# Convolution, attention and experts on eight cores: low halves on GpSimd, a 128-row bias matmul, one more image in the moments, and a new order

## The chip, the cores and the metric

The kernel runs on all 8 cores of one Trainium2 chip, one program on each. Each core has TensorE (PE; its weight loads are listed as PEld), VectorE (DVE), ScalarE (ACT), GpSimd (POOL) and SyncE (SP), which issues the transfers. The metric is the device time of the slowest core in microseconds; lower is better.

## The reference

x is 32 images of 128 channels, 28 x 28 pixels. Three parts follow one another.

1. A binary residual block: the signs of x are convolved (3 x 3) with the signs of w1, normalised per channel over the whole batch (mean and variance over all 32 images), and the signs of that convolved with the signs of w2. x is added as a residual, the sum is again normalised per channel over the batch and clipped to -1..1.
2. Per image, with its 784 pixels as tokens: layer norm, additive attention in a band of 32 tokens (tanh of query plus key, a weighted sum over 32 units, softmax, weighted values), added to the tokens.
3. Layer norm, a router over 8 experts (top 2, softmax weights), and for every token and expert gelu(x w1 + b1) w2 + b2, weighed by the router and added to the tokens.

## The kernel before

Every core convolves all 32 images, since the batch statistics need them, and does parts 2 and 3 for its own four images alone. Images go in pairs through the convolutions: one matmul carries both images of a pair, scaled apart, and the "high" image is rounded out of the result by ScalarE, the "low" one is what remains. For the second normalisation the mean and variance of each image come either from VectorE's statistics operation (two halves of an image each, `half_moments`) or from a running sum (`accum_out`) on VectorE and a sum of squares on ScalarE (`residual_squares`, the helper at L759). At the end of the second convolution all these entries meet in one aggregate, and the scale and shift of the normalisation follow (`affine`).

The attention works in two batches of half an image for each of the four images: b is the batch, j the image. `batch_norm` and `clip` make the tokens of a half; `turn_windows` transposes and centres them on TensorE; `square_windows` (ScalarE), `window_sum` and `window_var` (VectorE) and `window_rstd` (GpSimd, a power) make their layer norm, `normalise` applies it. `spread_rstd` on TensorE needs the rstd of all four images, and `keep_rstd`, `scale_queries` and `scale_keys` need `spread_rstd`. Then eight times per batch: `add` (VectorE, or GpSimd for 2 and 5), `tanh` (ScalarE), `score` (TensorE). `keep_scores` and `turn_scores` lead to the softmax (`band`, `band_max`, `subtract_max`, `exp`, `sum`, `inverse`, `divide`), `widen` (GpSimd), `turn_probs`, `keep_probs`, `weigh_values`, `add_values`.

The experts work on eight chains of 392 tokens: chain n is batch n // 4, image n % 4. `turn_t1`, `square_t1`, `t1_sum`, `t1_var`, `t1_rstd` (GpSimd), `t1_normalise`, `turn_x2`, `high_x2`, `low_x2` make the normalised tokens as two f16 halves; `logits`, `logit_sum`, `top`, `top_index`, `gap`, `gate`, `chosen`, `tilt`, `weights`, `copy_weights`, `turn_weights` and `keep_weights` make the router's weights. SyncE writes these to memory and reads them back spread over 128 partitions (`spread_weights`, three buffers). Then for each expert e: `up` (three f16 passes), `gelu` (ScalarE), `weigh` (VectorE: hidden times spread weight, both in SBUF), `down` into one accumulator bank. Before the first `down` of a chain a matmul adds the bias: b2 as a stack of three times eight rows (`b2hl`), times the router's weights (`cTh`). For 18 of the 64 products `down` is three f16 passes instead of one f32 matmul (two passes): `high_product` (ScalarE) rounds the weighed product to f16, and `low_product` (VectorE) makes the rest. `hidden` has 6 buffers, `weighed` 4, the split halves 2.

The order of the steps in parts 2 and 3 is one list, `ORDER`. Each engine walks through it and issues the steps that are its own; waits on semaphores do the rest. An engine works strictly in the order of the list, so a step that has to wait holds up all that stand behind it on that engine, and steps of different engines may run in another order than they are listed.

Of the kernel before, what the change touches and what calls it, by code (L numbers as in the profile page):

```python
# [67 lines left out]
EDGE = 8  # L68
# [39 lines left out]
    window_rstd 0 2, clip 0 1, batch_norm 0 1, batch_norm 0 2, batch_norm 0 3, clip 0 2, clip 0 3, turn_windows
    0 1, turn_windows 0 2, window_sum 0 0, window_sum 0 1, turn_windows 0 3, window_var 0 0, window_var 0 1,
    window_sum 0 2, window_sum 0 3, high_w1 0 0, window_var 0 2, window_var 0 3, normalise 0 0, normalise 0 1,  # L110
    normalise 0 2, clip 1 0, normalise 0 3, clip 1 1, clip 1 2, clip 1 3, square_windows 0 0, square_windows 0
    1, scale_queries 0 0, window_rstd 0 3, scale_keys 0 0, add 0 0, queries 0 0, add 0 1, add 0 2, add 0 3,
    low_w1 0 0, add 0 4, keys 0 0, spread_rstd 0 0, turn_windows 1 0, turn_windows 1 1, square_windows 0 2,
    window_sum 1 0, add 0 5, square_windows 0 3, batch_norm 1 0, batch_norm 1 1, batch_norm 1 2, batch_norm 1 3,
    add 0 6, window_sum 1 1, add 0 7, window_var 1 0, window_rstd 1 0, window_var 1 1, window_sum 1 2,
    window_sum 1 3, window_rstd 1 1, keep_rstd 0 0, window_var 1 2, turn_windows 1 2, turn_windows 1 3,
    window_rstd 1 2, score 0 0, normalise 1 0, normalise 1 1, window_var 1 3, normalise 1 2, band 0 0, band 0 1,
    queries 1 0, band_max 0 0, window_rstd 1 3, band_max 0 1, put_queries 0 0, subtract_max 0 0, subtract_max 0
    1, score 0 1, square_windows 1 0, square_windows 1 1, score 0 2, score 0 3, keep_warm 0 0, square_windows 1
    2, band 0 2, score 0 4, score 0 5, sum 0 0, band_max 0 2, score 0 6, score 0 7, widen 0 0, inverse 0 0,  # L120
    turn_scores 0 0, low_w2 0 0, subtract_max 0 2, divide 0 0, scale_queries 1 0, scale_keys 1 0, tanh 0 0, tanh
    0 1, tanh 0 2, sum 0 1, add 1 0, keys 1 0, spread_rstd 1 0, add 1 1, turn_probs 0 0, band 0 3, add_values 0
    0, keep_warm 0 1, weigh_values 0 0, tanh 0 3, band_max 0 3, tanh 0 4, add 1 2, add 1 3, add 1 4, score 1 0,
    tanh 0 5, turn_t1 0 0, square_windows 1 3, score 1 1, router_halves 0 0, tanh 0 6, tanh 0 7, inverse 0 1,
    high_w2 0 0, keep_scores 0 0, score 1 2, t1_sum 0 0, add 1 5, score 1 3, score 1 4, score 1 5, normalise 1
    3, t1_var 0 0, divide 0 1, add 1 6, t1_normalise 0 0, add 1 7, turn_x2 0 0, low_x2 0 0, exp 0 0, exp 0 1,
    turn_probs 0 1, keep_rstd 1 0, put_queries 1 0, score 1 6, keep_probs 0 0, exp 0 2, residual 0 0, tanh 1 0,
    tanh 1 1, logits 0 0, logit_sum 0 0, t1_rstd 0 0, tanh 1 2, square_t1 0 0, subtract_max 0 3, tanh 1 3, up 0
    0, top 0 0, tanh 1 4, weigh_values 0 1, gap 0 0, sum 0 2, tanh 1 5, tanh 1 6, high_x2 0 0, top_index 0 0,
    add_values 0 1, score 1 7, keep_probs 0 1, chosen 0 0, inverse 0 2, tilt 0 0, turn_t1 0 1, weights 0 0, sum  # L130
    0 3, round_weights 0 0, rest_weights 0 0, inverse 0 3, divide 0 2, divide 0 3, turn_weights 0 0, t1_sum 0 1,
    up 0 1, up 0 2, t1_var 0 1, tanh 1 7, exp 0 3, band 1 0, gate 0 0, t1_normalise 0 1, band_max 1 0,
    turn_scores 1 0, up 0 3, subtract_max 1 0, gelu 0 0, low_x2 0 1, copy_weights 0 0, turn_probs 0 2, turn_x2 0
    1, widen 0 1, widen 0 2, residual 0 1, logit_sum 0 1, up 0 4, up 0 5, top 0 1, gap 0 1, top_index 0 1,
    t1_rstd 0 1, add_values 0 2, chosen 0 1, keep_scores 1 0, tilt 0 1, weights 0 1, square_t1 0 1, low_t1 0 2,
    round_weights 0 1, logits 0 1, weigh_values 0 2, weigh 0 0, weigh 0 1, weigh 0 2, up 0 6, up 0 7, t1_sum 0
    2, rest_weights 0 1, t1_var 0 2, keep_weights 0 0, gelu 0 1, gelu 0 2, gelu 0 3, weigh 0 3, keep_probs 0 2,
    turn_t1 0 2, sum 1 0, t1_normalise 0 2, high_x2 0 1, weigh 0 4, weigh 0 5, weigh 0 6, low_x2 0 2, residual 0
    2, gelu 0 4, weigh 0 7, gelu 0 5, exp 1 0, logit_sum 0 2, inverse 1 0, down 0 0, down 0 1, down 0 2,
    turn_weights 0 1, gate 0 1, top 0 2, high_t1 0 2, copy_weights 0 1, down 0 3, add_values 0 3, widen 0 3, up  # L140
    1 0, up 1 1, top_index 0 2, turn_x2 0 2, divide 1 0, turn_probs 0 3, down 0 4, down 0 5, square_t1 0 2, gelu
    0 6, gelu 0 7, logits 0 2, t1_rstd 0 2, t1_rstd 0 3, keep_weights 0 1, high_x2 0 2, gelu 1 0, keep_probs 0
    3, gelu 1 1, gelu 1 2, high_t1 0 3, gap 0 2, chosen 0 2, weigh_values 0 3, up 1 2, up 1 3, low_t1 0 3, down
    0 6, down 0 7, turn_t1 0 3, tilt 0 2, gelu 1 3, up 1 4, up 1 5, down 1 0, up 1 6, up 1 7, gate 0 2,
    square_t1 0 3, gelu 1 4, finish 0 0, weights 0 2, round_weights 0 2, gelu 1 5, gelu 1 6, weigh 1 0, weigh 1
    1, copy_weights 0 2, weigh 1 2, down 1 1, turn_weights 0 2, gelu 1 7, up 2 0, up 2 1, keep_weights 0 2, down
    1 2, rest_weights 0 2, down 1 3, widen 1 0, t1_sum 0 3, weigh 1 3, t1_var 0 3, weigh 1 4, weigh 1 5, turn_x2
    0 3, t1_normalise 0 3, weigh 1 6, low_x2 0 3, residual 0 3, weigh 1 7, logit_sum 0 3, high_x2 0 3, top 0 3,
    keep_probs 1 0, gelu 2 0, add_values 1 0, gelu 2 1, high_t1 1 0, top_index 0 3, gate 0 3, down 1 4,
    turn_probs 1 0, gap 0 3, gelu 2 2, down 1 5, chosen 0 3, low_t1 1 0, logits 0 3, weigh_values 1 0, tilt 0 3,  # L150
    down 1 6, down 1 7, finish 1 0, weights 0 3, weigh 2 0, gelu 2 3, up 2 2, up 2 3, square_t1 1 0, turn_t1 1
# [1437 lines left out]
```

## Time and profile before

| | before |
|---|---|
| median of 3 runs | 288.49 us (287.87 to 288.78) |
| profiled execution | 287.23 us, span of its slowest core 285.5 us |
| spans of the eight cores | 282.2 to 285.5 us |
| PE busy | 258.2 us, 90% |
| DVE busy | 243.8 us, 85% |
| ACT busy | 209.6 us, 73% |
| POOL busy | 58.4 us, 20% |

The profile is of one execution, on its slowest core, core 4; times are counted from the start of the span. Busy is the time in which an engine has an instruction under way. Matmuls are pipelined: a row's time is one matmul's own, and the next may start before it ends, so the distance of starts tells how fast they go. "Idle before" is the time in which the engine stood still ahead of an instruction, and the name behind it is what ended that. The first 69 us are the first convolution, the second ends about 131 us, the attention's first steps follow, and from about 192 us the experts take most of the time.

### The profile page before, as it was taken

What the parts mean: (1) busy time and instruction counts of PE and PEld (TensorE: products, weight loads), DVE (VectorE), ACT (ScalarE), POOL (GpSimd) and SP (SyncE); (2) the same over time, 40 slices, a digit from 0 to 9 for tenths busy, and PEclk for the clock granted to TensorE, in tenths of its full rate; (3) what the DMA queues carried; (4) which work ended last, traced back from release to release, by engine and by line L of the source; (5) the groups of instructions that cost most, each with busy time, mean ns of one, the idle gap of its engine ahead of it and who ended that gap; (6) DMA issues with size and microseconds to landing.
All of it is one profiled execution on the core that took longest, in us unless ns stands there. A gap on an engine that the chain in (4) does not pass through costs nothing.

```text
span 285.5 us, 5090 instructions; the slowest of 8 cores (282.2 to 285.5 us)
## 1 busy us (share of the span) xinstructions
PE 258.2 (90%) x1681; PEld 149.9 (53%) x1681; DVE 243.8 (85%) x609; ACT 209.6 (73%) x388; POOL 58.4 (20%) x75
## 2 busy tenths in 40 slices
PE   5799999997999999987669596979999999999995
PEld 2455555564555555545433251645665666665552
DVE  1489999998799999876999899887989889898785
ACT  1349999892579999998699589975647775776752
POOL 8300000005000000001575586311061210200000
PEclk9999999999999999999999999997999999999999
DMA  6999999200000000000000000071506346073470
GB/s 160 295 323 319 330 325 311 63 2 0 0 0 5 0 2 0 0 2 2 0 3 0 2 0 0 5 171 55 227 5 252 84 175 239 19 254 107 153 282 28
DMA packets 12202, 30.00 MB, mean 105 GB/s; under 512 B 2216, under 2 KB 6032, under 8 KB 12176
## 3 DMA queue, kind: packets, MB, share of 16 engines
q1 hardware_dynamic: 12176, 29.69, 31.9%
q8 instruction: 13, 0.21, 0.3%
q14 instruction: 13, 0.11, 0.1%
HBM read 27.98 MB, written 1.71 MB: 104 GB/s over the span
## 4 chain that ended last, share of the span: by engine, by line
PE 60%; DVE 15%; ACT 10%; DMA 7%; issue 6%; POOL 2%; SPq 0%; DVEq 0%; ACTq 0%; POOLq 0%
PE psX L1558 12%; PE psA L1347 8%; PE psW L1347 6%; PE psF L1347 6%; PE psX L1347 6%; DMA arena<-in_x_dram 4%; DVE arena L532 4%; ACT arena L862 4%; DMA arena<-token_weights 2%; ACT arena L759 2%; PE psA L1533 2%; PE psX L1533 2%; PE psX L1535 2%; PE psX L1534 2%; PE psA L1534 2%
## 5 line engine op out<-in xcount | busy, mean ns | idle before, releaser
L759 ACT ACTIVATE arena<-arena 128x784 bf16<-128x784 f32 (+1 forms) x52 | 44.0, 847 | 0.4
L1289 DVE TENSOR_TENSOR arena<-arena 128x392 f32<-128x392 f32 x64 | 35.5, 586 | 5.2 <-PE psX L1558 2.7
L1558 PE MATMUL psX<-arena,w2f 128*128 128x392 f32 x92 | 39.2, 525 | 0.8 <-DVE arena L1289 0.7
L755 ACT ACTIVATE arena<-arena 128x784 f16<-128x784 f32 (+1 forms) x34 | 27.5, 810 | 0.4
L1347 PE MATMUL psW<-arena 128*128 128x392 f16 x144 | 25.8, 333 | 1.8 <-DVE arena L972 1.8
L1347 PE MATMUL psA<-arena 128*128 128x392 f16 x144 | 25.8, 332 | 1.6 <-DVE arena L972 1.6
L1347 PE MATMUL psX<-arena 128*128 128x392 f16 x144 | 25.8, 332 | 0.1
L1347 PE MATMUL psF<-arena 128*128 128x392 f16 x144 | 25.8, 332 | 0.0
L862 ACT ACTIVATE arena<-arena,bh 128x1568 f32<-128x1568 f32 x16 | 24.6, 1593 | 1.4 <-DVE arena L532 1.4
L675 POOL TENSOR_TENSOR bnv<-bnv,neg_half 128x1 f32<-128x1 f32 x2 | 1.2, 576 | 115.1 <-DVE bnv L1047 115.1
L930 ACT ACTIVATE arena<-psA,rwT 128x392 f32<-128x392 f32 x32 | 18.6, 580 | 4.0 <-PE psA L1535 3.7
L930 ACT ACTIVATE arena<-psX,rwT 128x392 f32<-128x392 f32 x32 | 18.6, 581 | 3.7 <-PE psX L1535 3.5
L730 POOL TENSOR_TENSOR arena<-arena,neg_half 98x4 f32<-98x4 f32 x8 | 9.5, 1194 | 55.8 <-DVE arena L1227 55.7
L1347 PEld LDWEIGHTS psW<-arena 128*128 128x128 f16 x144 | 13.9, 97 | 12.4 <-DVE arena L972 2.2
L1347 PEld LDWEIGHTS psA<-arena 128*128 128x128 f16 x144 | 13.9, 97 | 12.5 <-issue 1.8
L1558 PEld LDWEIGHTS psX<-arena,w2f 128*128 128x128 f32 x92 | 16.2, 196 | 7.1 <-issue 2.6
L1347 PEld LDWEIGHTS psX<-arena 128*128 128x128 f16 x144 | 13.9, 97 | 10.8 <-DVE arena L972 0.5
L1347 PEld LDWEIGHTS psF<-arena 128*128 128x128 f16 x144 | 14.0, 97 | 10.4
L1446 PE MATMUL psF<-arena,wa 128*32 128x392 f32 x128 | 13.4, 503 | 6.4 <-ACT arena L862 6.3
L972 DVE TENSOR_TENSOR arena<-arena 128x784 f16<-128x784 f16 x31 | 17.7, 572 | 0.6
L1084 DVE SCALAR_TENSOR_TENSOR arena<-arena 128x784 f32<-128x784 f32 x16 | 15.5, 970 | 1.0 <-ACT arena L749 1.0
L749 ACT ACTIVATE arena<-psA 128x784 f32<-128x784 f32 x8 | 6.6, 824 | 12.5 <-PE psA L1347 12.0
(228 smaller groups left out, 603.9 us busy)
## 6 DMA issues: line engine op xcount, KB each, us to landing
arena<-token_weights SPq DMA_DIRECT2D x16, 784.0 KB, 6.7
arena<-in_x_dram SPq DMA_DIRECT2D x15, 784.0 KB, 18.7
out_dram<-arena SPq DMA_DIRECT2D x7, 196.0 KB, 7.7
arena<-in_L_conv_w_dram SPq DMA_DIRECT2D x2, 576.0 KB, 11.8
w1f<-in_L_ffn_w_dram SPq DMA_DIRECT2D x1, 512.0 KB, 17.6
...
```

Source lines behind the costliest of these rows:

```text
L532: return e.tensor_tensor(o_, q_, k_, ALU.add)
L755: a_.activation(halves_of(conv1[:, 2 * g + 1, :])[:, h0:h1], halves_of(rounded[:, g % 2, :])[:, h0:h1], ACT.Copy, bias=-ROUND_EVEN, accum_ ...
L759: return a_.activation(squares, v, ACT.Square, accum_out=sums[:, 1, n:n + 1])
L862: a_.activation(v, v, ACT.Tanh, bias=bh4[:, 0:1]).then_inc(s_tanh, 1)
L930: a_.activation(hidden[:, v % HIDDEN_RING, :], up[v % 2][:, 0:HALF], ACT.Gelu, bias=rwT[:, 1, j:j + 1], scale=1.0 / W_SCALE).then_inc(s_ge ...
L972: v_.tensor_tensor(img(pads[:, n % PAD_RING, :])[:, 1:1 + SIDE, 1:1 + SIDE], rows_of(bits[:, g % 2, 0:T]), rows_of(bits[:, g % 2, T:]), AL ...
L1084: v_.scalar_tensor_tensor(xres[:, n, :], rounded[:, g % 2, :], ROUND_EVEN, xres[:, n, :], ALU.subtract, ALU.add, accum_out=sums[:, 0, at:a ...
L1289: v_.tensor_tensor(weighed[:, v % WEIGHED_RING, :], hidden[:, v % HIDDEN_RING, :], spread[:, b % SPREAD_RING, j * HALF:(j + 1) * HALF], AL ...
L1347: ins = mm(dst[:, b, 0:HALF], cw[:, c, k * P:(k + 1) * P], pad[:, b * ROWS + k // 3:b * ROWS + k // 3 + ROWS, k % 3:k % 3 + SIDE], start=( ...
L1446: ins = mm(psF[COLS * c:COLS * (c + 1), 0, 0:HALF], w_, h[:, (BLOCKS * b + j) % RING, at_:at_ + HALF], start=(j == 0), stop=(j == BLOCKS - 1))
L1533: mm(dst, w1hl[:, 0, j, :], high, start=True, stop=False)
L1558: mm(acc[:, 0:HALF], w2f[:, j, :], weighed[:, v % WEIGHED_RING, :], start=False, stop=(j == EXPERTS - 1)).then_inc(s_down, 1)
```

## The change

Five things, the last of which is the order.

- `low_product` goes from VectorE to GpSimd: the same subtraction, f32 minus f16 into f16, 128 x 392, 18 times.
- `b2hl` and `cTh` get 128 rows instead of 24; the rest is zero, by two memsets on GpSimd (one at the start, one with the memsets ahead of the attention, which also widens what `s_stats` stands for: TensorE's first `turn_windows` and ScalarE's first write of `cTh` wait for it). The bias matmul has 128 rows then.
- The low image of pair 13 gets its moments from two `half_moments` on VectorE, behind `high_residual` of pair 14, instead of a running sum and ScalarE's `residual_squares`. The aggregate has 6 + 29 entries instead of 4 + 30.
- `ORDER` is another permutation of the same 718 steps.
- POOL_ALL counts one memset more.

On ScalarE the new order has, among other things, `scale_w1`, `batch_norm` 0 1, 0 3, 1 0, 1 1, 1 2, `square_windows` 0 0, `batch_norm` 1 3, `square_windows` 0 1 to 0 3, 1 0, `high_w1`, `square_windows` 1 1, `keep_rstd` 0 0, `put_queries` 0 0, `square_windows` 1 2, 1 3, then `tanh` 0 0 to 0 7, `keep_scores` 0 0, `scale_w2`, `high_w2`, `exp` 0 0, 0 1, `keep_rstd` 1 0, `exp` 0 2, 0 3, `put_queries` 1 0, `keep_probs` 0 0, 0 1, then the second run of `tanh`, and `gelu` 0 0, `gate` 0 0, `gelu` 0 1 ahead of `copy_weights` 0 0. Before, `scale_w2` stood second, `high_w1` behind `batch_norm` 0 3 and ahead of the squares, `batch_norm` 1 0 to 1 3 behind `square_windows` 0 3, and `keep_probs` 0 1 and `exp` 0 3 around the end of the second run of `tanh`. On GpSimd `router_halves` moves from behind `add` 1 2 to behind the first `window_rstd`. On TensorE `turn_windows` 1 0, 1 1 and `keys` stand between `queries` 0 0 and `spread_rstd` 0 0, the two `keep_warm` runs stand ahead of `score` 0 0 and of `score` 0 4, and `turn_t1` 0 2 behind `down` 0 1. The core of the diff (of the order, the head of the list alone):

```diff
-    scale_w1 0 0, window_rstd 0 0, window_rstd 0 1, turn_windows 0 0, batch_norm 0 0, scale_w2 0 0, clip 0 0,
...
+    scale_w1 0 0, turn_windows 0 0, batch_norm 0 0, batch_norm 0 1, window_rstd 0 0, router_halves 0 0,
+    turn_windows 0 1, turn_windows 0 2, turn_windows 0 3, clip 0 0, clip 0 1, batch_norm 0 2, clip 0 2,
+    batch_norm 0 3, batch_norm 1 0, clip 0 3, clip 1 0, clip 1 1, batch_norm 1 1, batch_norm 1 2, window_sum 0
...
-POOL_WA, POOL_PADS, POOL_IDENT, POOL_ALL = 1, 2, 6, 21
+POOL_WA, POOL_PADS, POOL_IDENT, POOL_ALL = 1, 2, 6, 22
...
-        b2hl = sb("b2hl", [STACK, P], F16)
+        b2hl = sb("b2hl", [P, P], F16)
...
-        halves1, halves2 = 2 * (PAIRS - len(LOW_SUMMED)), 4
-        summed1, summed2 = PAIRS + len(LOW_SUMMED), IMAGES - 2
+        halves1, halves2 = 2 * (PAIRS - len(LOW_SUMMED)), 6
+        summed1, summed2 = PAIRS + len(LOW_SUMMED), IMAGES - 3
...
-        cTh, at = shared(arena, at, [STACK, 2, HALF], F16)
+        cTh, at = shared(arena, at, [P, 2, HALF], F16)
...
-            return g if high else LAST + g
+            return g if high else LAST + g - (g == LAST - 1)
...
+            link(g_.memset(b2hl[:, :], 0.0))
...
-            g_.tensor_tensor(b2hl[:, :], b2low[:, :], b2f[:, :], ALU.add).then_inc(s_fwok, 1)
+            g_.tensor_tensor(b2hl[0:STACK, :], b2low[:, :], b2f[:, :], ALU.add).then_inc(s_fwok, 1)
...
-                      k4[:, 0:KPAD], k4[:, KPAD + HALF:], sc[:, 0:EDGE], sc[:, EDGE + HALF:]):
+                      k4[:, 0:KPAD], k4[:, KPAD + HALF:], sc[:, 0:EDGE], sc[:, EDGE + HALF:], cTh[:, :, :]):
                 ins = g_.memset(v, 0.0)
             ins.then_inc(s_stats, 1)
...
+                if name == "low_product":
+                    v = EXPERTS * b + j
+                    k, high, low = split_at(v)
+                    pool.wait_ge(s_ph, k + 1)
+                    g_.tensor_tensor(low, weighed[:, v % WEIGHED_RING, :], high, ALU.subtract).then_inc(s_pl, 1)
...
-            residual_squares(LAST - 2, 0)
...
-                    a_.activation(cTh[:, n % 2, :], first_bank(n)[0:STACK, 0:HALF], ACT.Copy).then_inc(s_cTh, 1)
+                    if n == 0:
+                        act.wait_ge(s_stats, 1)
+                    a_.activation(cTh[0:STACK, n % 2, :], first_bank(n)[0:STACK, 0:HALF], ACT.Copy).then_inc(s_cTh, 1)
...
-                                        accum_out=sums[:, 0, at:at + 1] if 0 < g < LAST else None).then_inc(s_resid[0], h1 - h0)
+                                        accum_out=sums[:, 0, at:at + 1] if g not in (0, LAST - 2, LAST) else None).then_inc(s_resid[0], h1 - h0)
...
+                if g == LAST - 1:
+                    for side in range(2):
+                        half_moments(s_resid[0], 2 * LAST - 2, xres[:, 2 * (LAST - 2), :], side)
...
-                if name == "low_product":
-                    v = EXPERTS * b + j
-                    k, high, low = split_at(v)
-                    dve.wait_ge(s_ph, k + 1)
-                    v_.tensor_tensor(low, weighed[:, v % WEIGHED_RING, :], high, ALU.subtract).then_inc(s_pl, 1)
```

## Rows read from the trace of the kernel before

**Rows 1.** Two of the eight cores: span and mean granted TensorE clock.

```profile
core 0: 282.2 us, clock 1.000
...
core 2: 285.4 us, clock 0.982
```

**Rows 2.** Windows by stage: length, then each engine's busy time, clock, DMA share.

```profile
216.00:228.00 12.00, 11.99 (x80) 7.40 (x79) 10.41 (x46) 9.42 (x20) 2.52 (x2) 1.00 0.40 129
```

**Rows 3.** Waits of TensorE, 196.5 to 282.5 us: in total, times, longest.

```profile
PE psW L1492 <- issue: 0.2, 1, 0.2
```

**Rows 4.** The chain that ended last, 181 to 200 us: start, length, what.

```profile
185.39 6.71 DMA arena<-token_weights
```

**Rows 5.** Timeline of the second convolution's end, VectorE and ScalarE: start, length.

```profile
123.86 0.97 DVE L1092 SCALAR_TENSOR_TENSOR arena<-psF,arena 128x784 f32<-128x784 f32 x1 [1.51 <-PE psF L1356]
126.68 0.56 DVE L990 BATCH_NORM_STATS2 stats<-arena 128x6 f32<-128x392 f32 x1
128.31 0.86 ACT L759 ACTIVATE arena<-arena 128x784 bf16<-128x784 f32 x1
129.29 0.20 DVE L1041 TENSOR_TENSOR stats<-sums,stats 128x30 f32<-128x30 f32 x1 [1.39 <-ACT arena L759]
```

**Rows 6.** Timeline of TensorE around one chain's bias matmul (L1544).

```profile
205.84 0.33 PE L1534 MATMUL psX<-arena,w1hl 128*128 128x392 f16 x1
...
206.01 0.33 PE L1535 MATMUL psX<-arena,w1hl 128*128 128x392 f16 x1
...
206.27 0.33 PE L1544 MATMUL psX<-arena,b2hl 24*128 24x392 f16 x1
...
206.53 0.93 PE L1558 MATMUL psX<-arena,w2f 128*128 128x392 f32 x2
...
208.29 0.82 PE L1558 MATMUL psX<-arena,w2f 128*128 128x392 f32 x2
```

**Rows 7.** Lines of GpSimd and VectorE: busy us, mean ns, idle before.

```profile
L632 POOL MEMSET arena<- 128x2700 f16 x1 | 2.3, 2347 | 0.1
L703 POOL TENSOR_TENSOR w1hl<-w1f,w1hl 128x1024 f16<-128x1024 f32 x1 | 2.2, 2155 | 0.0
L700 POOL TENSOR_TENSOR rwhl<-rws,rwhl 128x8 f16<-128x8 f32 x1 | 0.2, 205 | 0.1
...
L1289 DVE TENSOR_TENSOR arena<-arena 128x392 f32<-128x392 f32 x64 | 35.5, 586 | 5.2 <-PE psX L1558 2.7 <-DMA arena<-token_weights 1.8 <-ACT arena L930 0.5
L1295 DVE TENSOR_TENSOR arena<-arena 128x392 f16<-128x392 f32 x18 | 10.0, 560 | 1.3 <-ACT arena L924 1.1
```

**Rows 8.** Timeline of the first window stage, ScalarE and GpSimd.

```profile
131.71 1.36 ACT L842 ACTIVATE arena<-arena,bnv 128x416 f32<-128x416 f32 x2 [0.57 <-DVE bnv L1122]
133.93 1.30 ACT L849 ACTIVATE arena<-psA 128x512 f32<-128x512 f32 x2
136.11 3.98 POOL L709 TENSOR_TENSOR arena<-arena,neg_half 128x4 f32<-128x4 f32 x4 [4.60 <-DVE arena L1161]
```

**Rows 9.** Timeline of GpSimd and VectorE at 213 us.

```profile
213.32 1.29 POOL L721 TENSOR_TENSOR arena<-arena,band 112x512 f32<-112x512 f32 x1 [1.16 <-PE psW L1468]
213.63 1.41 DVE L1289 TENSOR_TENSOR arena<-arena 128x392 f32<-128x392 f32 x1
```

**Rows 10.** Timeline of VectorE, 156 to 164 us.

```profile
156.75 0.69 DVE L1164 TENSOR_TENSOR arena<-psA,arena 128x512 f32<-128x512 f32 x1
...
160.07 0.49 DVE L1193 TENSOR_TENSOR arena<-psF,edges 112x128 f32<-112x128 f32 x2 [0.77 <-PE psF L1456]
...
163.73 2.03 DVE L532 TENSOR_TENSOR arena<-psX,arena 128x1792 f32<-128x1792 f32 x1
```

**Rows 11.** Timeline of TensorE ahead of the first weigh.

```profile
191.31 0.23 PE L1492 MATMUL psW<-centre,arena 128*98 128x128 f16 x1 [0.91 <-DVE arena L1219]
```

**Rows 12.** Window of core 2, 160 to 170 us: the clock is the third number from the end.

```profile
160.00:170.00 10.00, 7.25 (x70) 4.55 (x70) 8.05 (x19) 5.47 (x9) 6.94 (x5) 0.83 0.01 2
```

**Rows 13.** Timeline of TensorE, 159 to 165 us.

```profile
163.93 0.60 PE L1468 MATMUL psW<-ident,arena 112*128 112x112 f32 x4 [2.38 <-POOL arena L721]
```

More of the change, by code:

```diff
@@ L106 @@
 ORDER = """
-    scale_w1 0 0, window_rstd 0 0, window_rstd 0 1, turn_windows 0 0, batch_norm 0 0, scale_w2 0 0, clip 0 0,
[L108 to L151, printed above, removed]
@@ new lines @@
+    square_windows 1 0, normalise 0 1, high_w1 0 0, normalise 0 2, keys 0 0, spread_rstd 0 0, square_windows 1
+    1, keep_rstd 0 0, turn_windows 1 2, turn_windows 1 3, window_sum 1 0, window_sum 1 1, window_rstd 0 2,
+    window_rstd 0 3, normalise 0 3, low_w1 0 0, scale_queries 0 0, scale_keys 0 0, window_rstd 1 0, put_queries
+    0 0, window_rstd 1 1, square_windows 1 2, square_windows 1 3, keep_warm 0 0, window_var 1 0, window_var 1 1,
+    add 0 0, add 0 1, tanh 0 0, tanh 0 1, add 0 2, tanh 0 2, tanh 0 3, tanh 0 4, score 0 0, score 0 1,
@@ new lines @@
+    window_sum 1 2, tanh 0 5, tanh 0 6, add 0 3, add 0 4, add 0 5, score 0 2, tanh 0 7, score 0 3, window_sum 1
+    3, keep_warm 0 1, window_rstd 1 2, score 0 4, keep_scores 0 0, window_rstd 1 3, score 0 5, add 0 6, add 0 7,
+    normalise 1 0, scale_w2 0 0, score 0 6, score 0 7, window_var 1 2, window_var 1 3, widen 0 0, widen 0 1,
+    turn_scores 0 0, normalise 1 1, normalise 1 2, high_w2 0 0, band 0 0, band 0 1, band 0 2, exp 0 0, band 0 3,
+    band_max 0 0, band_max 0 1, queries 1 0, subtract_max 0 0, keys 1 0, spread_rstd 1 0, exp 0 1, turn_probs 0
@@ new lines @@
+    0, subtract_max 0 1, band_max 0 2, keep_rstd 1 0, exp 0 2, weigh_values 0 0, sum 0 0, turn_probs 0 1,
+    band_max 0 3, exp 0 3, inverse 0 0, put_queries 1 0, turn_t1 0 0, keep_probs 0 0, keep_probs 0 1,
+    subtract_max 0 2, subtract_max 0 3, divide 0 0, sum 0 1, tanh 1 0, tanh 1 1, score 1 0, scale_queries 1 0,
+    inverse 0 1, scale_keys 1 0, normalise 1 3, square_t1 0 0, score 1 1, score 1 2, score 1 3, divide 0 1,
+    score 1 4, turn_x2 0 0, score 1 5, score 1 6, add 1 0, add_values 0 0, add 1 1, add 1 2, add 1 3, add 1 4,
@@ new lines @@
+    sum 0 2, tanh 1 2, tanh 1 3, tanh 1 4, logits 0 0, tanh 1 5, inverse 0 2, t1_sum 0 0, sum 0 3, inverse 0 3,
+    low_w2 0 0, tanh 1 6, add 1 5, up 0 0, high_x2 0 0, t1_var 0 0, weigh_values 0 1, t1_rstd 0 0, add 1 6, tanh
+    1 7, t1_normalise 0 0, up 0 1, gelu 0 0, gate 0 0, gelu 0 1, turn_t1 0 1, copy_weights 0 0, divide 0 2,
+    square_t1 0 1, add 1 7, keep_weights 0 0, low_x2 0 0, residual 0 0, turn_weights 0 0, keep_scores 1 0,
+    divide 0 3, logit_sum 0 0, top 0 0, high_x2 0 1, gelu 0 2, score 1 7, turn_scores 1 0, keep_probs 0 2, gelu
@@ new lines @@
+    down 0 0, down 0 1, turn_t1 0 2, gap 0 1, weigh 0 0, weigh 0 1, copy_weights 0 1, down 0 2, tilt 0 1, gelu 0
+    7, up 1 0, down 0 3, low_t1 0 2, weigh 0 2, weigh 0 3, turn_weights 0 1, gelu 1 0, keep_weights 0 1, weights
+    0 1, up 1 1, weigh 0 4, up 1 2, down 0 4, t1_sum 0 2, round_weights 0 1, turn_x2 0 2, gelu 1 1, gelu 1 2,
+    t1_var 0 2, rest_weights 0 1, sum 1 0, turn_probs 0 3, high_x2 0 2, inverse 1 0, t1_normalise 0 2,
+    keep_probs 0 3, weigh 0 5, weigh 0 6, weigh 0 7, up 1 3, up 1 4, gelu 1 3, logits 0 2, gate 0 2, up 1 5,
```

97 lines of the change are left out of this document (57 added, 40 removed).

## The prediction

> **What bounds the kernel now.** I read the views in this order: cores, windows by stage, the chain that ended last, then the timeline of each stage that the change touches. The cores differ by 3.2 us: core 0 needs 282.2 us at full clock, core 2 285.4 us at a mean of 0.982 [rows 1]. So part of the time, which is that of the slowest core, is clock. The windows say what the last third is: between 216 and 228 us TensorE is busy for 11.99 of 12 us, VectorE 10.41, ScalarE 9.42, GpSimd 2.52 [rows 2]. One chain (half an image through the experts) passes there per 12 us. Busy TensorE is not proof, because matmuls overlap; the starts are. The waits are better: from 196.5 us to the last matmul TensorE's list of waits holds a single one of 0.2 us [rows 3]. So the tail, from the first weigh to the end, is TensorE's: what shortens VectorE there buys nothing by itself, and what shortens TensorE or starts the tail earlier counts in full. Its start is set by the first chain's router weights: they go out to memory and come back spread, 6.71 us that stand whole on the chain of waits [rows 4]. Before that the kernel hangs on waits between engines (the rstd of all four images, the tanh, the softmax).
>
> **The second convolution's end.** ScalarE's squares run back to back, the last at 128.31, and VectorE, idle for 1.39 us, goes on at 129.29 only when it is over [rows 5]. One square less there takes 0.86 us and its read of the accumulator (together 1.0) off the path. In its place VectorE makes two statistics of 0.56 us [rows 5], pipelined about 1.0. They sit behind high_residual of pair 14, just ahead of the low residual at 123.86, in front of which VectorE idles for 1.51 us [rows 5]: hidden; without that cover they would cost 1.0 and the gain would be nothing. Term: -1.0.
>
> **The bias matmul with 128 rows.** What is left are holes too short for that list. Ordinary f16 passes start 0.17 us apart (205.84, 206.01). The bias matmul starts 0.26 later, at 206.27, and the pass behind it again 0.26 later, at 206.53. That one and its twin, an f32 pair, take 0.93 instead of the 0.82 of an ordinary pair [rows 6]. Its 24 rows thus cost some 0.3 us beyond its columns, for a weight load that isn't hidden. With 128 rows it has the shape of its neighbours. The columns stay, so I take all 0.3 away, in each of the seven chains whose bias matmul is inside TensorE's run (that of chain 0 falls into the wait for the weights): -2.1; bounds 0 and -2.1. Its price is a memset of two 24-row tiles grown to 128 rows: 784 halves by the rate of 2.35 us for 2,700 is 0.7 us of GpSimd [rows 7]. GpSimd idles 4.60 us ahead of 136.11 [rows 8], so its memsets end at 131.5 and now about 132.2; who waits is TensorE's first window transposition, whose result the square at 133.93 takes [rows 8], so it starts near 132.6. Hidden, by 0.4 us; at most +0.3 otherwise.
>
> **The low halves on GpSimd.** No row shows this instruction there. The same operation and types took 205 ns for 8 columns and 2,155 for 1,024 [rows 7]: by a line between them 0.94 us for 392, bounds 0.56 (VectorE's own) and 2.16. Eighteen make 17 us on an engine that is busy 2.5 of 12 us [rows 2]. VectorE loses 18 of 0.56 us, 10 us over the tail [rows 7], but TensorE is the bound, so I count 0. What it can cost is the port. At 213.32 GpSimd begins a two-input product of 1.29 us. The weigh issued at 213.63, both inputs in SBUF, takes 1.41 and ends 0.4 us after GpSimd: it was held [rows 9], where the mean weigh takes 0.59 [rows 7]. So each low product can hold a weigh, up to 0.85 us, and be held by one. The GPSIMD Engine Reference of the Trainium skill (section Key points) has the rule: GpSimd shares its SBUF interfaces with VectorE and contends with instructions with two SBUF inputs; the trace agrees with its 1.41 us, and by the rule applied to all 18 the sum would be that of the first rival below, by the row's chance of overlap the one I use. The 64 weighs fill 35.5 us [rows 7] of a tail of 90, so perhaps half of the 18 hit one: 18 x 0.4 = 7 us, less than the 10 given back. Weighed products run two or three experts ahead of TensorE, which hides most of it. Term: +0.4, bounds 0 and +3.
>
> **The new order, up to the first router weights.** I follow the new queues with the durations of before. (a) ScalarE now does batch_norm 1 0, 1 1 and 1 2 (0.65 each, by the two that take 1.36 from 131.71) ahead of square_windows 0 0, where high_w1 stood: instead of at 133.93 the squares start at 131.71 + 1.36 + 1.95 = 135.0, and batch_norm 1 3 follows the first. On GpSimd router_halves (three operations of 0.2 us, the size of the 8-column one of [rows 7], with waits 0.8) stands behind the first rstd; the four rstds took 3.98 us in a row [rows 8]. VectorE has normalise 0 0 ahead of window_sum 0 3. The fourth rstd ends about 1.7 us later, and for it spread_rstd, both scalings and the first add wait. (b) normalise 0 3 and the window sums of 1 0 and 1 1 now precede scale_queries: +0.3. (c) square_windows 1 3 leaves the first run of tanh: -0.4. (d) Between turned scores at 160.07 and add 1 0 at 163.73 [rows 10] VectorE now also does band 0 3, band_max 0 3, subtract_max 0 3, inverse 0 1, divide 0 1 (0.2 to 0.25 each, as the pairs at 160.07) and normalise 1 3 (0.69) [rows 10]: +1.8; the whole second run of tanh stands behind it. (e) keep_probs 0 1 and exp 0 3 leave that run, but widen 0 1 and keep_probs 0 1 now hold its first tanh, and gelu 0 1 stands before copy_weights: +0.3. Sum +3.7, bounds +1.9 (if half of it runs inside waits that are there anyway) and +4.1 (without (c)). The transfer behind is as long as before. (f) turn_t1 0 2, which ran in the wait for the weights from 191.31 on [rows 11], now follows down 0 1. Its eight f16 passes of 0.23 overlap; with their starts about a quarter apart that is +0.45. Finish, stores and the ends of queues move with the chains: 0, as TensorE's own work covers them.
>
> **The clock.** In core 2 the granted clock averages 0.83 between 160 and 170 us, so 1.2 instead of 2.4 GHz for a third of it [rows 12]; in the profiled core TensorE has idled there for 2.38 us at 163.93, waiting for the widened probabilities [rows 13]. The new order puts window transpositions into the first such hole and keep_warm passes elsewhere. Between nothing and the whole 3.2 us between cores 0 and 2 [rows 1] I take half: -1.6.
>
> **The sum** is -1.0 - 2.1 + 0.4 + 3.7 + 0.45 - 1.6 = -0.15, on a profiled execution of 287.23 us (span 285.5, 1.7 around it). The median of the runs is 288.49, 1.3 above; I put the sum on it: 288.4, no change.
>
> **Rivals.** First, slower: the port decides. Place: low products and weighs of chains 2 to 7. If all 18 hold a weigh for 0.85, VectorE gets 15 us for the 10 it lost, and its 10.4 of 12 us become 11.5 in a chain that TensorE now could do in 11.7; every unlucky order then stalls a down. Price up to +3: 291.3. It decides from 12 held weighs of 18 on, where VectorE has lost the 10 us again, if a down waits right behind them. For it: the weigh issued under a GpSimd product was held to its end. Against: TensorE's lead. Second, slower: the clock doesn't recover, since the new order leaves waits of about 2 us, before the widened probabilities above all: -1.6 falls away, 290.0. Third, faster: the queue walk is too strict, as waits overlap, and the order costs +1.9: 286.6. Fourth, faster: TensorE keeps its full clock in all cores, -1.6 more: 286.8. Fifth, the bias matmul doesn't do what it should: if the 0.1 us holes come from something else than its rows, -2.1 falls away: 290.5.
>
> **From cases to numbers.** The forecast of 288.4, with its own range of 287.6 to 289.4, gets 0.29. Port 0.17, clock lost 0.13, bias 0.05: slower 0.35. Overlapped order 0.19, full clock 0.17: faster 0.36. A measurement of this kernel can tell about 0.3%, 0.9 us, from no change. Lowest is the order at half, the clock in full and no port, 284.5; highest the port in full with the clock lost, near 293. I cut a tenth off either end: 285.4 to 291.4.
>
> **What would show it.** Right, step by step: the last square before the statistics ends 1.0 us earlier against the start of the tail of the second convolution; passes start 0.17 apart on both sides of the bias matmul; GpSimd shows 18 products of about 0.94 us, and VectorE some weighs of up to 1.4; the first GpSimd rstds end 1.7 us later after batch_norm 0 0, add 1 0 3.5 later, the first weights leave 3.7 later; from the first weigh to the last matmul it takes 1.7 us less than before in a core at full clock. The forecast is wrong if the first weights leave less than 2 us later, if TensorE waits in the tail for low halves, or if the granted clocks of the cores don't come nearer to 1.

## The result, and the profile after

The changed kernel takes 289.16 us (median of 20 runs) against 287.39 us of the kernel before in runs taken beside it on the same chips. The ratio is 1.0058, 95% interval 1.0042 to 1.0074: slower by 1.7 us. The forecast was no change (288.4), and 0.35 for slower.

The profiled execution of the changed kernel has a span of 287.1 us, in core 2. First the cores [rows 1]: span and mean granted clock.

```profile
core 0: 283.6 us, clock 1.000
core 1: 286.7 us, clock 0.993
core 2: 287.1 us, clock 0.993
core 3: 285.0 us, clock 0.993
core 4: 285.0 us, clock 0.988
...
```

Core 0 ran at full clock before and after and went from 282.2 to 283.6 us, so the program itself lost time. The clocks of the others didn't come to 1. Where it was lost is read from four points in every core: the first `batch_norm` of the attention, the moment the first chain's weights leave for memory, the first `weigh`, the last matmul. The table has every kernel of this study; columns are us, over the eight cores of the profiled execution (mean, lowest or median as headed). "Tail" is first `weigh` to the start of the last matmul.

| kernel | first batch_norm, mean | from there to the weights leaving: lowest, mean | from there to the first weigh, mean | tail, median |
|---|---|---|---|---|
| before | 131.17 | 51.82, 52.75 | 7.93 | 88.32 |
| changed | 130.11 | 54.57, 55.33 | 7.56 | 89.25 |
| x1 warm passes moved | 129.94 | 54.56, 54.58 | 7.54 | 89.26 |
| x2 low halves back on VectorE | 129.98 | 54.57, 55.33 | 7.52 | 91.97 |
| q1 changed, old order | 129.93 | 52.16, 53.29 | 7.83 | 88.84 |
| x3 before, low halves on GpSimd | 130.86 | 51.82, 52.84 | 7.95 | 90.16 |
| x4 before, new order | 131.03 | 54.59, 55.15 | 7.61 | 93.47 |
| y1 before, bias 128 rows | 131.25 | 52.16, 53.06 | 7.96 | 86.66 |
| y2 before, moments | 130.37 | 51.82, 53.36 | 7.80 | 88.29 |
| y3 y1 + y2, warm passes moved | 130.29 | 52.16, 53.68 | 7.88 | 86.37 |
| y4 before, 18 unused products | 131.19 | 51.84, 53.14 | 7.90 | 94.54 |
| z1 y1 + y2 + z3 | 130.02 | 52.16, 52.18 | 7.81 | 86.72 |
| z2 before, no low products | 131.30 | 51.82, 53.28 | 8.09 | 87.63 |
| z3 before, two holes filled | 131.09 | 51.82, 51.82 | 7.84 | 88.28 |

The lowest of the third column is a core at full clock; mean minus lowest is what the clock costs on average up to there. From before to changed the means give -1.06 for the end of the convolution, +2.75 for the order at full clock, -0.17 for the clock, -0.37 for the transfer, and the mean tail (88.54 to 89.21) +0.67: +1.82 us in the mean core, beside the +1.67 of the ratio, which goes by the slowest.

The second convolution's end [rows 5], core 2, VectorE and then ScalarE: three squares in a row instead of four, and the two new statistics in VectorE's idle time.

```profile
122.73 1.03 DVE L997 BATCH_NORM_STATS2 stats<-arena 128x6 f32<-128x392 f32 x2
124.33 0.97 DVE L1099 SCALAR_TENSOR_TENSOR arena<-psF,arena 128x784 f32<-128x784 f32 x1 [0.57 <-PE psF L1361]
...
128.72 0.20 DVE L1048 TENSOR_TENSOR stats<-sums,stats 128x29 f32<-128x29 f32 x1 [0.35 <-ACT arena L765]
```

```profile
125.67 0.84 ACT L765 ACTIVATE arena<-arena 128x784 bf16<-128x784 f32 x1
...
127.73 0.86 ACT L765 ACTIVATE arena<-arena 128x784 bf16<-128x784 f32 x1
```

The first window stage [rows 8], ScalarE and then GpSimd: the first square starts at 134.21, 3.03 us behind the first `batch_norm` there; it was 2.22. The router's halves stand between the first rstd and the other three.

```profile
131.18 3.12 ACT L847 ACTIVATE arena<-arena,bnv 128x416 f32<-128x416 f32 x5 [1.55 <-DVE bnv L1132]
134.21 0.57 ACT L854 ACTIVATE arena<-psA 128x512 f32<-128x512 f32 x1
```

```profile
130.47 1.19 POOL L692 MEMSET arena<- 128x32 f32 x9
136.18 1.02 POOL L710 TENSOR_TENSOR arena<-arena,neg_half 128x4 f32<-128x4 f32 x1 [4.52 <-DVE arena L1171]
137.17 0.25 POOL L699 TENSOR_SCALAR rws<-rwT 128x8 f32<-128x8 f32 x1
...
137.92 3.00 POOL L710 TENSOR_TENSOR arena<-arena,neg_half 128x4 f32<-128x4 f32 x3
```

The windows of 160 to 170 us [rows 12] in cores 2 and 4 (the clock is third from the end), and TensorE's hole there [rows 13]:

```profile
160.00:170.00 10.00, 7.12 (x76) 5.07 (x74) 9.57 (x25) 6.10 (x11) 5.76 (x4) 0.84 0.01 2
...
160.00:170.00 10.00, 6.83 (x62) 5.44 (x56) 8.84 (x19) 5.14 (x10) 7.63 (x4) 0.66 0.01 2
```

```profile
164.81 0.60 PE L1473 MATMUL psW<-ident,arena 112*128 112x112 f32 x4 [2.25 <-POOL arena L727]
```

Core 0 alone has 1.00 in that window; the other seven 0.66 to 0.84, where before five had 1.00 and three 0.83. A reading of 0.83 is one stretch of 3.4 us at 1.2 GHz. The stretch that four cores had near 140 us before is gone; this was core 2's:

```profile
137.00:147.00 10.00, 7.29 (x76) 6.08 (x68) 9.32 (x16) 5.86 (x11) 7.14 (x6) 0.83 0.00 1
```

The transfer of the first weights in core 2's chain [rows 4]: 6.26 instead of the 6.71 of core 4 before.

```profile
187.80 6.26 DMA arena<-token_weights
```

The tail: the window [rows 2], TensorE's waits of core 2 from 196.5 us on [rows 3], the bias matmul [rows 6], `turn_t1` [rows 11], two lines [rows 7], and one weigh beside a product on GpSimd [rows 9].

```profile
216.00:228.00 12.00, 11.72 (x80) 7.49 (x79) 10.08 (x39) 9.35 (x21) 4.66 (x5) 1.00 0.23 69
```

```profile
PE psW L1523 <- DVE arena L1289: 1.1, 2, 0.9
PE psA L1538 <- ACT arena L937: 0.5, 1, 0.5
PE psX L1549 <- DVE arena L1306: 0.4, 1, 0.4
```

```profile
207.06 0.22 PE L1497 MATMUL psW<-centre,arena 128*98 128x128 f16 x1
...
207.51 0.33 PE L1538 MATMUL psX<-arena,w1hl 128*128 128x392 f16 x1
...
207.84 0.33 PE L1540 MATMUL psX<-arena,w1hl 128*128 128x392 f16 x1
208.01 0.33 PE L1549 MATMUL psX<-arena,b2hl 128*128 128x392 f16 x1
208.17 1.48 PE L1563 MATMUL psX<-arena,w2f 128*128 128x392 f32 x4
```

```profile
L1299 DVE TENSOR_TENSOR arena<-arena 128x392 f32<-128x392 f32 x64 | 38.1, 625 | 6.9 <-DMA arena<-token_weights 3.1 <-ACT arena L937 1.9 <-PE psX L1563 0.8
L721 POOL TENSOR_TENSOR arena<-arena 128x392 f16<-128x392 f32 x18 | 17.4, 975 | 34.0 <-ACT arena L931 34.0
```

```profile
263.22 0.93 POOL L721 TENSOR_TENSOR arena<-arena 128x392 f16<-128x392 f32 x1 [1.98 <-ACT arena L931]
```

```profile
263.33 1.24 DVE L1299 TENSOR_TENSOR arena<-arena 128x392 f32<-128x392 f32 x1
```

The bias matmul starts 0.17 behind its neighbour and so does the next. But TensorE, which had waited once for 0.2 us, now waits for router weights, gelus and `finish`, and the mean weigh has grown from 586 to 625 ns.

### The profile page after: what moved, and what is told of

Read it like the earlier page. It is cut to its first block, busy times and chain, and to the rows that moved or that the text cites. A ratio compares the mean times of both kernels' runs of the same rounds, so it can differ in the third digit from the quotient of the medians.

```text
span 287.1 us, 5090 instructions; the slowest of 8 cores (283.6 to 287.1 us)
## 1 busy us (share of the span) xinstructions
PE 258.4 (90%) x1681; PEld 150.8 (53%) x1681; DVE 240.8 (84%) x592; ACT 208.0 (72%) x386; POOL 76.3 (27%) x95
## 4 chain that ended last, share of the span: by engine, by line
PE 51%; DVE 20%; ACT 11%; DMA 9%; issue 6%; POOL 1%; SPq 0%; DVEq 0%; ACTq 0%; POOLq 0%
PE psX L1563 8%; PE psA L1352 8%; PE psW L1352 6%; PE psF L1352 6%; PE psX L1352 6%; DVE arena L532 4%; DMA arena<-token_weights 4%; DMA arena<-in_x_dram 4%; ACT arena L867 4%; DVE arena L1299 2%; ACT arena L765 2%; PE psA L1538 1%; PE psA L1485 1%; PE psW L1523 1%; PE psA L1540 1%
## 5 line engine op out<-in xcount | busy, mean ns | idle before, releaser
L1299 DVE TENSOR_TENSOR arena<-arena 128x392 f32<-128x392 f32 x64 | 38.1, 625 | 6.9 <-DMA arena<-token_weights 3.1
L765 ACT ACTIVATE arena<-arena 128x784 bf16<-128x784 f32 (+1 forms) x51 | 43.2, 847 | 0.3
L1563 PE MATMUL psX<-arena,w2f 128*128 128x392 f32 x92 | 36.7, 499 | 1.6 <-DVE arena L1299 1.6
L721 POOL TENSOR_TENSOR arena<-arena 128x392 f16<-128x392 f32 x18 | 17.4, 975 | 34.0 <-ACT arena L931 34.0
L1352 PEld LDWEIGHTS psF<-arena 128*128 128x128 f16 x144 | 14.0, 97 | 10.4
L1451 PE MATMUL psF<-arena,wa 128*32 128x392 f32 x128 | 13.6, 503 | 6.4 <-ACT arena L867 6.2
```

The lines of the kernel that those rows point to most:

```text
L721: g_.tensor_tensor(low, weighed[:, v % WEIGHED_RING, :], high, ALU.subtract).then_inc(s_pl, 1)
L765: return a_.activation(squares, v, ACT.Square, accum_out=sums[:, 1, n:n + 1])
L1299: v_.tensor_tensor(weighed[:, v % WEIGHED_RING, :], hidden[:, v % HIDDEN_RING, :], spread[:, b % SPREAD_RING, j * HALF:(j + 1) * HALF], AL ...
L1352: ins = mm(dst[:, b, 0:HALF], cw[:, c, k * P:(k + 1) * P], pad[:, b * ROWS + k // 3:b * ROWS + k // 3 + ROWS, k % 3:k % 3 + SIDE], start=( ...
L1451: ins = mm(psF[COLS * c:COLS * (c + 1), 0, 0:HALF], w_, h[:, (BLOCKS * b + j) % RING, at_:at_ + HALF], start=(j == 0), stop=(j == BLOCKS - 1))
L1563: mm(acc[:, 0:HALF], w2f[:, j, :], weighed[:, v % WEIGHED_RING, :], start=False, stop=(j == EXPERTS - 1)).then_inc(s_down, 1)
```

## Experiments

All ratios are against the kernel before, taken beside each kernel on the same chip.

**The clock.** x1: in the changed kernel one step of TensorE moves, `keep_warm`, a run of unused passes that keeps TensorE busy (its own steps alone are shown).

```diff
-score 0 3, keep_warm 0 1, score 0 4 ... spread_rstd 1 0, turn_probs 0 0
+score 0 3, score 0 4 ... spread_rstd 1 0, keep_warm 0 1, turn_probs 0 0
```

> The changed kernel with one step of TensorE moved: the twelve passes of keep_warm 0 1 stand ahead of turn_probs 0 0, in the hole of 2.25 us at 162.5 us, instead of ahead of score 0 4. Everything else is as changed. Theory (clock): the failed step of the prediction is the clock; seven of eight cores ran 3.4 us or more at 1.2 GHz from 163 us on, right behind this hole. With the hole filled these windows vanish, the slowest core gains 1.3 to 1.7 us, and the time comes to 0.2 us above the kernel before, ratio 1.001 (0.998 to 1.003). Rival (the loss is in the tail): the clock windows only move or cost nothing on the path, ratio 1.005 to 1.007 as the changed kernel's 1.0058, or more if the passes hold up turn_probs.

Measured: 1.005 (1.003 to 1.0069), 288.39 us. The stretches at 163 us are gone, as core 2's window shows; two cores have one at 173 instead.

```profile
160.00:170.00 10.00, 7.30 (x80) 4.37 (x70) 10.00 (x19) 6.70 (x12) 7.66 (x4) 1.00 0.01 2
```

The weights now leave 54.58 us after the first `batch_norm` on average instead of 55.33. The theory that this recovers the loss falls: its ratio of 1.001 is outside the interval. Of the 0.75 us in the mean core 0.2 shows in the ratio (1.0058 to 1.005) and 0.8 in the medians; the intervals overlap, so the gain isn't resolved.

y3: the same move in the kernel before, with the bias and the moments of the change.

```diff
-turn_probs 0 0, keep_warm 0 1, weigh_values 0 0
+keep_warm 0 1, turn_probs 0 0, weigh_values 0 0
```

> The kernel before with the bias matmul of 128 rows, the moments of one more image, and keep_warm 0 1 one step earlier on TensorE (ahead of turn_probs 0 0, in the hole of 2.39 us); order and low products otherwise as before. Theory: -2.1 - 1.0 and up to -0.9 for the clock in the slowest core, 283.9 us, ratio 0.988 (0.985 to 0.992): the order and GpSimd's products are what made the changed kernel slow. Rival: bias and moments bring nothing without the new order, ratio 0.997 to 1.001.

Measured: 0.9972 (0.9946 to 0.9998). The expectation missed. The number is the rival's, but not its reason: `batch_norm` starts 0.9 us earlier and the tail is 86.37 instead of 88.32, so bias and moments do bring their part. The clock takes part of it back, 1.5 us up to the weights in the mean core: where the passes had been, TensorE now stood still, and four cores ran 6.8 us at 1.2 GHz from 165 us on. Core 4, 160 to 170 us and 170 to 180:

```profile
160.00:170.00 10.00, 7.84 (x72) 4.77 (x60) 9.95 (x19) 6.96 (x9) 6.98 (x6) 0.80 0.01 2
170.00:180.00 10.00, 8.05 (x57) 2.82 (x56) 9.78 (x11) 7.67 (x7) 5.32 (x3) 0.68 0.00 0
```

z3: nothing is taken away; 13 unused passes go into each of two holes of the kernel before.

```diff
+                if name == "keep_warm" and b:
+                    pe.wait_ge(s_w1, 2)
+                    warm_up(13, (psX[:, 0, :], second)[j], ident16[:, :], expert_rows)
...
-keys 0 0, spread_rstd 0 0 ... turn_probs 0 0
+keys 0 0, keep_warm 1 0, spread_rstd 0 0 ... keep_warm 1 1, turn_probs 0 0
```

> The kernel before with the 13 unused passes of TensorE in each of the two holes (ahead of spread_rstd 0 0 and of turn_probs 0 0) and nothing else. It measures the clock term by itself. Prediction's step: the clock costs the slowest core up to 3.2 us and half of it can be had, -1.6 us, ratio 0.9945 (0.989 to 0.996). Rival: the clock falls elsewhere or the slowest core is slow for other reasons (start of the tokens, transfer of the weights), ratio 0.998 to 1.001.

Measured: 0.9964 (0.9939 to 0.9988), -1.0 us. All eight cores reach the weights within 0.02 us of each other; window of core 2:

```profile
160.00:170.00 10.00, 9.50 (x97) 5.61 (x89) 9.95 (x21) 6.70 (x9) 7.10 (x7) 1.00 0.01 2
```

So all that the clock costs between 131 and 183 us is worth 1.0 us (0.3 to 1.8 by the interval), not 3.2. The slowest core is still at 285.2 us, at a clock of 1.000: its tail is 90.50, since a gelu behind a late spread of weights holds TensorE for 2.1 us; and the cores begin `batch_norm` up to 2.6 us apart (130.0 to 132.6).

**The low halves.** x3: the kernel before, low products on GpSimd, where they stand among its steps as in the changed kernel.

```diff
-                    dve.wait_ge(s_ph, k + 1)
-                    v_.tensor_tensor(low, weighed[:, v % WEIGHED_RING, :], high, ALU.subtract).then_inc(s_pl, 1)
+                    pool.wait_ge(s_ph, k + 1)
+                    g_.tensor_tensor(low, weighed[:, v % WEIGHED_RING, :], high, ALU.subtract).then_inc(s_pl, 1)
```

> The kernel before with only the 18 low products moved to GpSimd; TensorE, VectorE and ScalarE keep the order of before, GpSimd has the tail's order of the changed kernel. Theory (port): held weighs and late low halves stall TensorE by about 2 us: ratio 1.007 (1.004 to 1.010). Rival (order): TensorE's lead hides them as the prediction took it, ratio 1.000 to 1.002.

Measured: 1.0086 (1.0054 to 1.0117), +2.5 us; the tail is 1.8 longer. The prediction's small term is out. TensorE's waits, core 6 from 196.5 us on:

```profile
PE psX L1555 <- POOL arena L720: 0.9, 3, 0.5
PE psX L1558 <- DVE arena L1294: 0.5, 1, 0.5
```

The first row is a low half that GpSimd finishes late, the second a late weigh. GpSimd's queue adds a third way: the last `t1_rstd` stands behind a low product and starts 1.73 us after its input is ready, 0.08 before; TensorE's wait behind it is 0.2 us.

y4: is x3's loss the late low half (first row), or the hold of VectorE (second)? Low products stay on VectorE, and GpSimd does 18 unused ones of the same shape.

```diff
+                if name == "low_dummy":
+                    k, high, low = split_at(EXPERTS * b + j)
+                    pool.wait_ge(s_ph, k + 1)
+                    link(g_.tensor_tensor(spare[:, :], w2f[:, 0:HALF // P + 1, :].rearrange("p e c -> p (e c)")[:, 0:HALF],
+                                          w1hl[:, 0, 0:HALF // P + 1, :].rearrange("p e c -> p (e c)")[:, 0:HALF], ALU.subtract))
```

> The kernel before, order and low products on VectorE as before, and 18 more subtractions on GpSimd of the same shape and types on the weights, into a spare tile, released as the low products are (behind ScalarE's rounding); nobody waits for them. It adds unused work and changes no result. Theory (port): these hold weighs as in the run with the low products on GpSimd, VectorE comes late and TensorE stalls: ratio 1.004 to 1.009. Rival (late halves): held weighs are hidden by the lead, what cost 1.75 us there is TensorE's wait for a low half that GpSimd finishes later: ratio 1.000 to 1.002.

Measured: 1.0216 (1.019 to 1.0242), far above both: +6.2 us, all in the tail (94.5 in five cores). VectorE's two lines with two SBUF inputs, core 6:

```profile
L1296 DVE TENSOR_TENSOR arena<-arena 128x392 f32<-128x392 f32 x64 | 38.9, 641 | 2.0 <-PE psX L1565 1.4 <-ACT arena L937 0.5
...
L1302 DVE TENSOR_TENSOR arena<-arena 128x392 f16<-128x392 f32 x18 | 13.6, 762 | 0.5 <-ACT arena L931 0.2
```

Weighs 38.9 us instead of 35.5, low products 13.6 instead of 10.0 [rows 7]: work that nobody waits for takes 7.0 us of VectorE in these two lines. All of VectorE in the tail is the third busy time of these windows (before in core 0, y4 in core 6, x3 in core 6):

```profile
190.38:278.68 88.30, 87.90 (x530) 53.84 (x530) 77.15 (x248) 58.15 (x125) 12.63 (x10) 1.00 0.46 146
192.03:286.55 94.52, 89.43 (x529) 53.12 (x530) 86.19 (x248) 58.07 (x125) 32.77 (x28) 1.00 0.47 139
190.92:280.98 90.06, 88.09 (x530) 53.66 (x530) 73.61 (x230) 57.70 (x125) 30.34 (x28) 1.00 0.55 147
```

In y4 it is busy 9.0 us more, and the tail grows by 6.2. (TensorE's wait behind a `t1_rstd` queued on GpSimd is 0.5 of it.) So about 0.7 of each added VectorE microsecond shows in the tail. What y4 doesn't do is split x3's cost: there VectorE is busy 3.5 us less than before, and the tail grows all the same. So x3 isn't slow for lack of VectorE time but by what comes late, and its own waits put the low halves (0.9) ahead of the weigh (0.5).

z2: the opposite, VectorE without the 10 us, and TensorE without the waits for them.

```diff
+                    g_.memset(halves[:, :, HALF:], 0.0).then_inc(s_pl, 1)
...
                 if name == "low_product":
...
-                    v_.tensor_tensor(low, weighed[:, v % WEIGHED_RING, :], high, ALU.subtract).then_inc(s_pl, 1)
+                    pass
...
-                        pe.wait_ge(s_pl, k + 1)
+                        pe.wait_ge(s_pl, 1)
```

> The kernel before without the 18 subtractions of the low halves: the halves are set to zero once on GpSimd, VectorE does nothing for them, TensorE does its three passes all the same. The products lose their low halves. It measures what 10 us of VectorE in the tail are worth. Prediction's step: TensorE is the bound, so nothing, ratio 0.999 to 1.001. Theory (both engines bound the tail): TensorE's short waits shrink by 1 to 3 us, ratio 0.990 to 0.997.

Measured: 0.9978 (0.9959 to 0.9997), between the two expectations; the tail is 0.7 shorter. VectorE's busy time in it is 69.52 us, 7.6 less than before (core 3):

```profile
191.47:279.07 87.60, 87.24 (x530) 54.23 (x530) 69.52 (x230) 57.96 (x125) 11.92 (x10) 1.00 0.50 150
```

Given back, VectorE's time is worth 0.1 of itself; taken, 0.7. That reads as a lead of TensorE that is just used up in the kernel before.

x2: the changed kernel with the low products back on VectorE (the edit of x3 reversed), each at the place where it ran by time.

> The changed kernel with the 18 low products back on VectorE, each where it ran by time in the changed kernel's trace; all else as changed, each engine's order too. Theory (port): in chains 5 to 7 some nine weighs take 0.8 to 1.3 us beside a low product of GpSimd, and the router weights of the last image come 1.1 us late to TensorE; without that the tail loses about 2 us: ratio 0.999 to 1.001 against the kernel before. Rival (order): the tail's new stalls come from the order of the chains, VectorE gets ten us more work in it and the time stays at 1.006 or goes to 1.010.

Measured: 1.0169 (1.0147 to 1.0191): both theories missed upwards, the port's by far. With the low products back on VectorE at these places the new order's tail is 91.97, against 89.25 with them on GpSimd. Core 0, from 196.5 us on:

```profile
PE psX L1560 <- DVE arena L1300: 1.4, 1, 1.4
PE psW L1497 <- DVE arena L1224: 0.7, 1, 0.7
```

Other places for the 18 steps on VectorE were not tried.

**Bias and moments, each alone.** y1 takes the edits of `b2hl`, `cTh` and their memsets, y2 those of `half_moments`, `residual_squares` and the entries.

```diff
-        b2hl = sb("b2hl", [STACK, P], F16)
+        b2hl = sb("b2hl", [P, P], F16)
```

> The kernel before with the bias matmul of 128 rows alone. Theory (the prediction's term): 0.3 us in each of seven chains, -2.1 us, ratio 0.9927 (0.991 to 0.995). Rival: the holes around the bias matmul come from something else than its 24 rows, ratio 0.999 to 1.001. From the two runs that share the new order, with and without bias and moments, the tails differ by 1.4 us, which lies nearer to the theory.

Measured: 0.9964 (0.9931 to 0.9996). The tail is 86.33 to 86.36 in four cores, where before six had 88.28 to 88.33: -1.95. The ratio is above the range foreseen (0.991 to 0.995). One reason is the memset, which isn't hidden: weights leave 0.34 later. The other is the other four cores, with tails of 86.97 to 88.41, in three of which a weigh waits 1.8 to 2.0 us for the spread weights; why these come late there was not tried. TensorE's waits in core 1:

```profile
PE psW L1495 <- issue: 0.2, 1, 0.2
PE psA L1536 <- ACT arena L933: 0.2, 1, 0.2
```

```diff
-            residual_squares(LAST - 2, 0)
...
+                if g == LAST - 1:
+                    for side in range(2):
+                        half_moments(s_resid[0], 2 * LAST - 2, xres[:, 2 * (LAST - 2), :], side)
```

> The kernel before with the low image of pair 13 in the moments operation alone. Theory (the prediction's term): one square of 0.86 us and its read leave the path, -1.0 us, ratio 0.9965 (0.995 to 0.998). Rival: the two statistics on VectorE hold up the residuals behind them and the end of the convolution stays, ratio 1.000 or above.

Measured: 0.9975 (0.9956 to 0.9993); the first `batch_norm` is 0.8 earlier on average. Over all fourteen profiles the seven kernels without the moments begin it at 130.86 to 131.30, the seven with them at 129.93 to 130.37: -1.0 in the mean. Both terms hold, y1's in the tail alone.

**The order.** x4 is the kernel before with the new list, low products on VectorE as in x2.

> The kernel before with only the new order; low products on VectorE where they ran by time in the changed kernel, bias matmul with 24 rows, moments as before. Theory (port): the order costs 2.7 us up to the first router weights and gives 0.8 back on their transfer, the clock gives nothing: +1.9 us, ratio 1.0065. Rival (order): the order also brings the tail's 2.6 us of stalls: +4.5 us, ratio 1.0155. Prediction's own term: +3.7 + 0.45 - 1.6 = +2.55 us, ratio 1.009.

Measured: 1.0246 (1.0218 to 1.0273), +7.1 us, worse than all three expected: the start as foreseen (weights 2.77 later), the tail +5.2, with waits like those of x2 (1.4 us for one low product in core 4). q1 undoes only the order in the changed kernel: the other edits stay, TensorE, VectorE and ScalarE get the list before, and GpSimd has the list before up to `widen` 1 0 and the new one from there on, so that the low products have a place.

> The changed kernel with the order of before on TensorE, VectorE and ScalarE (GpSimd has before's order up to the attention's last step and the changed kernel's behind it, so that the low products have a place). Bias, moments and low products on GpSimd are as changed. Theory: the order is the largest loss, 2.7 us up to the first router weights less 0.8 on their transfer and some 1.2 in the tail; what is left is -1.95 for the bias in the tail, +0.33 for its memset, -1.1 for the moments, +1.75 for the low products: -1.0 us, ratio 0.9965 (0.993 to 1.000). Rival: the parts don't add up, the low products on GpSimd alone eat what bias and moments give, ratio 1.003 to 1.007 as the changed kernel.

Measured: 1.0006 (0.9983 to 1.0029): nearer to the theory than to the rival, above its range. Core 4, at full clock up to 280 us, has a tail of 88.84, with these waits:

```profile
PE psX L1560 <- POOL arena L721: 0.9, 3, 0.5
PE psX L1563 <- DVE arena L1299: 0.5, 1, 0.5
PE psA L1506 <- DVE arena L1242: 0.5, 1, 0.5
```

Against y1's 86.34 the low products on GpSimd cost 2.5 us here. The new order adds 0.4 to the tail (89.25), so with the low products on GpSimd it is about 1.5 us slower than the old one overall (1.0058 against 1.0006), nearly all of it at the start.

**A version that beats both.** z1 takes bias and moments of the change and the two filled holes of z3; order and low products stay as before.

> The kernel before with the bias matmul of 128 rows, the moments of one more image, and 13 unused passes of TensorE in each of two holes: ahead of spread_rstd 0 0 (2.38 us) and ahead of turn_probs 0 0 (2.39 us); keep_warm 0 0 and 0 1 stay, as do the order and the low products of before. Theory: -1.95 in the tail as the run with the bias alone, -1.1 at the end of the convolution, and up to 3 us of clock in the slowest core, 283 us, ratio 0.985 (0.980 to 0.990). Rival: the clock falls in the next hole, as it did when keep_warm was only moved, ratio 0.992 to 0.996.

Measured: 0.9897 (0.986 to 0.9934), 285.13 us: 2.4 us below the kernel before by medians, 3.0 by the ratio. Weights leave within 0.04 us of each other in all cores; their spans are 278.7 to 283.4 us.

## Why the prediction was wrong, by its steps

**The clock, -1.6: failed.** This step made "no change" out of a slowdown. It took the 3.2 us between cores 0 and 2 for what the slowest core loses to the clock, and half of it for recovered. Of these 3.2, core 2 does lose 2.25 on the way to the weights (they leave 54.07 us after `batch_norm`, in core 0 51.82); 0.97 is a later start. But core 2 isn't the slowest of that profile. That is core 4, whose weights leave at 51.82 as well: its 3.3 us over core 0 are 0.84 of start, 0.98 of transfer and 1.46 of tail. It has one stretch at 1.2 GHz too, but at the head of the tail, behind the wait for the first weights, and none in the holes of 140 and 163 us:

```profile
189.00:199.00 10.00, 8.38 (x41) 4.72 (x41) 7.74 (x27) 5.61 (x11) 1.25 (x1) 0.83 0.45 120
```

So even without any cost of the clock up to the weights (z3) the time falls by 1.0 only. Nor did the new order recover that 1.0: it closed the stretches near 140 us and opened them at 163 in seven cores, and the mean cost went from 0.93 to 0.76 us. It was the second rival, for its reason: a wait of about 2 us ahead of the widened probabilities. Its 290.0 against 288.49 (+1.5) is near what was measured (+1.7), but by luck, as other errors (low halves, order) stand beside it. So is it that 289.16 lies in the forecast's own range: the kernel before took 287.39 beside it, not 288.49.

**Low halves, +0.4: mis-sized, 2.5 measured in the old order.** The durations were right (0.94 predicted, 0.975 the mean) and the hold too, though rarer than thought: seven weighs over 0.8 us in core 0, two of which were there before, not nine. The Trainium skill (GPSIMD Engine Reference, section 1, Specifications) names the condition: GpSimd contends with VectorE's instructions that have two SBUF inputs. The trace agrees: 1.24 us at 263.33 instead of 0.56. What failed is the sentence that TensorE's lead hides most of it, and the step named only the port as a cost: in x3 the larger wait is for the low half itself. The first rival asked for 12 held weighs; seven did. The price hangs on the order: moved to GpSimd the products cost the tail 2.5 us in the old order (q1 against y1) and save 2.7 in the new one (91.97 in x2, 89.25 changed). In the changed kernel's own tail no core's TensorE waits for a low half. The tail was to shrink by 1.7 us in a core at full clock; core 0 went from 88.30 to 89.26.

**Order up to the first weights, +3.7: 2.75 measured**, inside its bounds. At full clock, against the first `batch_norm`: fourth rstd +1.4 (1.7 predicted), first `add` still +1.35 (so (b) was nothing), `add` 1 0 +2.1 (3.5), weights +2.75. The waits overlapped in part, as the third rival had it. The transfer behind, taken as equal, was 0.4 shorter on average; why was not tried.

**Right in size:** the convolution's end -1.06 (-1.0; cover as described); bias -1.95 in y1's tail (-2.1); `turn_t1` 0 2, 0.45 between 207.06 and 207.51 (0.45). The bias's memset, hidden in the sum, cost 0.34 in the old order (bound 0.3); in the new one the first rstd is later for other reasons: x4 has no such memset and leaves at the same 54.6.

**The sum of errors:** clock +1.4, low halves +2.1, bias +0.15, order -0.95, transfer -0.4, about 2.3 for the 2.0 between -0.15 and +1.82. It books the low halves in the old order and the order after them; the other way round the same tail splits otherwise. Two sums in the prediction itself are off: the first rival's +3 replaces the +0.4, so it is 291.0 and not 291.3, and the tail's own terms with the 0.45 of `turn_t1` 0 2 give -1.25, not -1.7.
